# Fetching one gather tile of every 32nd group on SyncE, row by row

## The diff under test

In groups 48, 80, ..., 400 (twelve of them) the last of the four tiles is no longer gathered by GpSimd. SyncE loads the group's 512 source indices into one partition, and then, four rows in each of the 32 groups before, reads one index at a time into a register and issues a plain DMA of that one 1 KB row, into one of four buffers that lie in memory unused by then. VectorE multiplies the keys of such a group, and makes its messages, in two instructions: three tiles from the ring, one from the buffer apart.

```diff
@@ -29,6 +29,9 @@
 XBUFS = 4
 ATTRS = 4
 LAG = 5
+SIDES = 4
+SIDE_EVERY = 32
+SIDE_START = 16
 NEAREST, FURTHEST, SETTLED, FALL = 3, 18, 125, 7
 BIG = 1.0e6
 HALF_WINDOW, BASE, STRAYS, FIRST, OPEN = range(5)
@@ -93,6 +96,18 @@
 
         return 2 * c - (c >= CH)
 
+    def is_side(g):
+
+        return g > SIDE_START and (g - SIDE_START) % SIDE_EVERY == 0
+
+    def side_of(g):
+
+        return (g - SIDE_START) // SIDE_EVERY - 1
+
+    def rows_landed(g):
+
+        return sum(TILES - is_side(h) for h in range(g % RINGS, g + 1, RINGS)) * 16
+
     def odd_copies(c):
 
         return c - (c >= CH)
@@ -131,7 +146,7 @@
         hot = sb("hot", [P, HOTS, TILES, P])
         hotT = sb("hotT", [P, 2, GROUP], BF16)
         q_near = sb("q_near", [P, QROWS, dim], BF16)
-        feats = sb("feats", [3, 2, FEATS, GROUP], BF16)
+        feats_side = sb("feats_side", [33, 2, FEATS, GROUP], BF16)
         prod = sb("prod", [P, GROUP])
         msg = sb("msg", [P, MSGS, TILES, MW])
         score = sb("score", [P, TILES * HEADS])
@@ -162,8 +177,11 @@
         rstd = sb("rstd", [P, LATE])
         late = sb("late", [1, 1])
 
+        feats = feats_side[0:3, :, :, :]
+        side_idx = feats_side[32:33, 0, :, :].rearrange("p f e -> p (f e)").bitcast(I32).rearrange("p (a e) -> p a e", a=2)
         x_in = hot[:, 0:XBUFS, :, :]
         x_last = prod[:, 0:dim]
+        side = early_xT[:, :, :].rearrange("p a (b d) -> p (a b) d", d=2 * dim)
         place_rows = hotT[0:3, :, :].rearrange("r s e -> r (s e)").bitcast(I32)[:, 0:G]
         stray_row = msg[0:1, 1, :, :].rearrange("p t m -> p (t m)")[:, 0:G]
         late_y = prod[:, 0:LATE * dim].rearrange("p (w d) -> p w d", d=dim)
@@ -239,6 +257,8 @@
         q_in = [sem(f"q_in{i}") for i in range(QROWS)]
         attr_in = [sem(f"attr_in{i}") for i in range(ATTRS)]
         kv_in = [sem(f"kv_in{i}") for i in range(RINGS)]
+        side_idx_in = [sem(f"side_idx_in{i}") for i in range(2)]
+        side_in = [sem(f"side_in{i}") for i in range(SIDES)]
         go = sem("go")
         attr_tr = sem("attr_tr")
         attrT_ok = sem("attrT_ok")
@@ -402,9 +422,33 @@
             sp.wait_ge(x_pad, 1)
             sp.dma_start(x_res[0:LAST_NODES, WIN - 1, :], x[(WIN - 1) * P:n_nodes, :]).then_inc(x_res_in, 16)
 
+            def load_side_indices(k):
+                first = (SIDE_START + (k + 1) * SIDE_EVERY) * GROUP
+                sp.dma_start(side_idx[0:1, k % 2, :], src[first:first + GROUP].rearrange("(p e) -> p e", p=1))\
+                    .then_inc(side_idx_in[k % 2], 16)
+
+            def load_side_rows(k, i):
+                per_step = P // SIDE_EVERY
+                if i == 0:
+                    sp.wait_ge(side_idx_in[k % 2], (k // 2 + 1) * 16)
+                    if k >= SIDES:
+                        sp.wait_ge(msg_ok, SIDE_START + (k - SIDES + 1) * SIDE_EVERY + 1)
+                    else:
+                        sp.wait_ge(kv_mm, products_of(CHX))
+                for p in range(i * per_step, (i + 1) * per_step):
+                    edge = p * TILES + TILES - 1
+                    node = sp.value_load(side_idx[0:1, k % 2, edge:edge + 1], min_val=0, max_val=n_nodes - 1)
+                    sp.dma_start(side[p:p + 1, k % SIDES, :], kv_table[bass.ds(node, 1), :])\
+                        .then_inc(side_in[k % SIDES], 16)
+
             def load_group(g):
 
                 nonlocal bases
+                k, i = divmod(g - SIDE_START, SIDE_EVERY)
+                if i == SIDE_EVERY - 4 and SIDE_START + (k + 2) * SIDE_EVERY < G:
+                    load_side_indices(k + 1)
+                if k >= 0 and SIDE_START + (k + 1) * SIDE_EVERY < G:
+                    load_side_rows(k, i)
                 load_attr(g)
                 if g % FEATS == FEATS - 1 and 2 <= (g + 1) // FEATS <= (G - 1) // FEATS:
                     load_feats((g + 1) // FEATS)
@@ -549,7 +593,7 @@
                 if g == RINGS - SPARE:
                     pool.wait_ge(near_stored, 16)
                     pool.wait_ge(unturned, 1)
-                for t in range(TILES):
+                for t in range(TILES - is_side(g)):
                     follow_tensor(g, t)
                     if g < EARLY_GROUPS:
                         nc.gpsimd.indirect_dma_start(
@@ -1079,10 +1123,16 @@
                     dve.wait_ge(kv_even, CH + g + 1)
                     dve.wait_ge(kv_odd, odd_copies(CH + g) + 1)
                 else:
-                    dve.wait_ge(kv_in[u], (g // RINGS + 1) * TILES * 16)
+                    dve.wait_ge(kv_in[u], rows_landed(g))
                 tiles = prod[:, :].rearrange("p (t d) -> p t d", d=dim)
-                nc.vector.tensor_tensor(tiles, kv[:, u, :, 0:dim],
-                                        psE[:, g % 2, :].rearrange("p (t d) -> p t d", d=dim), ALU.mult).then_inc(ke, 1)
+                edges = psE[:, g % 2, :].rearrange("p (t d) -> p t d", d=dim)
+                n = TILES - is_side(g)
+                last = nc.vector.tensor_tensor(tiles[:, 0:n, :], kv[:, u, 0:n, 0:dim], edges[:, 0:n, :], ALU.mult)
+                if is_side(g):
+                    k = side_of(g)
+                    dve.wait_ge(side_in[k % SIDES], (k // SIDES + 1) * P * 16)
+                    last = nc.vector.tensor_tensor(tiles[:, n, :], side[:, k % SIDES, 0:dim], edges[:, n, :], ALU.mult)
+                last.then_inc(ke, 1)
                 meanwhile(0)
                 dve.wait_ge(ke, g + 1)
                 dve.wait_ge(q_sel, g + 1)
@@ -1102,9 +1152,17 @@
 
             def messages(g):
                 dve.wait_ge(exp_ok, g + 1)
-                nc.vector.tensor_tensor(per_head(msg[:, g % MSGS, :, 0:dim]), per_head(kv[:, g % RINGS, :, dim:2 * dim]),
-                                        exp_scores(g).unsqueeze(3).to_broadcast([P, TILES, HEADS, DH]),
-                                        ALU.mult).then_inc(msg_ok, 1)
+                n = TILES - is_side(g)
+                last = nc.vector.tensor_tensor(per_head(msg[:, g % MSGS, 0:n, 0:dim]),
+                                               per_head(kv[:, g % RINGS, 0:n, dim:2 * dim]),
+                                               exp_scores(g)[:, 0:n, :].unsqueeze(3).to_broadcast([P, n, HEADS, DH]),
+                                               ALU.mult)
+                if is_side(g):
+                    last = nc.vector.tensor_tensor(per_head(msg[:, g % MSGS, n:TILES, 0:dim]),
+                                                   per_head(side[:, side_of(g) % SIDES:side_of(g) % SIDES + 1, dim:2 * dim]),
+                                                   exp_scores(g)[:, n:TILES, :].unsqueeze(3)
+                                                   .to_broadcast([P, 1, HEADS, DH]), ALU.mult)
+                last.then_inc(msg_ok, 1)
 
             def load_windows(g, n):
 
```

## What the kernel has to compute

```python
# x: 6250 x 128, src and dst: 206250 node numbers (dst sorted), edge_attr: 206250 x 128
def reference(x, src, dst, edge_attr_128, WQ, WK, WV, WE):
    Qh, Kh, Vh = (x @ WQ), (x @ WK), (x @ WV)          # each N x 8 heads x 16
    Eh = edge_attr_128 @ WE                            # edges x 8 x 16
    score = einsum('ehd,ehd,ehd->eh', Kh[src], Qh[dst], Eh) / sqrt(16)
    score = exp(clip(score, -5.0, 5.0))
    msg = Vh[src] * score[:, :, None]
    wV = segment_sum(msg, dst)                         # N x 8 x 16
    Z = segment_sum(score, dst)
    return layernorm(x + (wV / (Z[:, :, None] + 1e-06)).reshape(N, 128))
```

## The kernel as it stood

| | us |
|---|---|
| time, median of 3 runs (lowest to highest) | 2053.64 (2052.85 to 2054.27) |
| the profiled execution's own time | 2052.79 |
| its span | 2051.0 |
| TensorE matmul busy | 1525.8 (74%) |
| VectorE busy | 1488.9 (73%) |
| ScalarE busy | 1386.8 (68%) |
| GpSimd busy | 1530.8 (75%) |
| software queue (gathers): 76864 packets, 209.29 MB | 35.9% of 16 engines' span |
| hardware queue: 203746 packets, 144.18 MB | 25.7% of 16 engines' span |
| mean granted TensorE clock, share of full | 0.892 |

### One profiled run, no edit

How to read it: one execution, slowest core, us unless ns; L and a number is a source line. 1 busy time by engine, 2 the same in 40 slices (tenths; PEclk the granted TensorE clock), 3 DMA queues, 4 the chain that set the end, 5 groups by cost and what they waited for, 6 DMA issues and landing times.

```text
span 2051.0 us, 40006 instructions
## 1 busy us (share of the span) xinstructions
PE 1525.8 (74%) x10440; PEld 1270.7 (62%) x10441; DVE 1488.9 (73%) x3809; ACT 1386.8 (68%) x3716; POOL 1530.8 (75%) x1629
## 2 busy tenths in 40 slices
PE   7687878778786777777776767767776777777674
PEld 6566766666665666666665556556565666666564
DVE  5587778788787776777677677767776776777676
ACT  5587777777776676666666666666666666666663
POOL 6777777777777777777777777777777777777774
PEclk9999899999999898898889989988989998889887
DMA  9678666666666666565666656656565665665562
GB/s 292 205 198 236 176 177 173 180 174 180 172 180 166 168 172 168 163 174 167 166 167 171 167 164 171 169 167 168 165 171 162 172 170 161 169 170 167 164 171 79
DMA packets 281410, 356.31 MB, mean 174 GB/s; under 512 B 144640, under 2 KB 177615, under 8 KB 281186
## 3 DMA queue, kind: packets, MB, share of 16 engines
q0 software_dynamic: 76864, 209.29, 35.9%
q1 hardware_dynamic: 203746, 144.18, 25.7%
q10 hardware_dynamic: 576, 0.26, 0.0%
HBM read 337.59 MB, written 15.97 MB: 172 GB/s over the span
## 4 chain that ended last, share of the span: by engine, by line
PE 25%; issue 21%; DVE 18%; POOL 18%; DMA 10%; DVEq 8%; ACT 0%; SPq 0%; POOLq 0%; ACTq 0%
POOL kv L560 18%; PE psW L712 13%; DMA kv<-kv_table,src_idx 9%; DVEq L286 6%; DVE msg L1105 6%; PE psE L691 5%; DVE acc L1121 4%; DVE prod L1089 3%; PE psT L675 3%; DVEq L1121 2%; PE psF L683 1%; PE psE L635 1%; DVE score L1094 1%; DVE newton L1159 1%; PE psQ L701 0%
## 5 line engine op out<-in xcount | busy, mean ns | idle before, releaser
L560 POOL DMA_INDIRECT kv<-kv_table,src_idx x1580 | 1495.0, 946 | 486.2 <-issue 423.5
L712 PE MATMUL psW<-msg,hot 128*128 128x136 f32 x3224 | 542.3, 318 | 481.7 <-DVE msg L1105 480.2
L712 PEld LDWEIGHTS psW<-msg,hot 128*128 128x128 f32 x3224 | 465.2, 216 | 530.2 <-issue 506.9
L1084 DVE TENSOR_TENSOR prod<-kv,psE 128x512 f32<-128x512 f32 x403 | 275.8, 684 | 373.1 <-issue 184.4
L851 ACT ACTIVATE hot<-iota,local 128x128 f32<-128x128 f32 x1612 | 508.7, 386 | 0.0
L691 PE MATMUL psE<-w_e,attrT 128*128 128x128 f32 x3224 | 502.1, 302 | 0.0
L691 PEld LDWEIGHTS psE<-w_e,attrT 128*128 128x128 f32 x3224 | 423.4, 205 | 107.0 <-issue 107.0
L873 ACT ACTIVATE psW<-clipped 128x32 f32<-128x32 f32 x403 | 81.1, 201 | 575.2 <-DVE clipped L1100 568.0
L1121 DVE TENSOR_TENSOR acc<-psW,acc 64x136 f32 x806 | 238.0, 295 | 106.9 <-PE psW L712 97.9
L856 ACT ACTIVATE hot<-hot,one 128x512 f32<-128x512 f32 x403 | 291.0, 722 | 13.1
L1089 DVE TENSOR_TENSOR prod<-prod,psQ 128x512 f32<-128x512 f32 x403 | 277.4, 688 | 12.7
(11 more groups left out here) (118 smaller groups left out, 542.2 us busy)
## 6 DMA issues: line engine op xcount, KB each, us to landing
attr<-in_edge_attr_dram SPq DMA_DIRECT2D x403, 256.0 KB
kv<-kv_table,src_idx POOLq DMA_INDIRECT x1580
q_near<-q_table SPq DMA_DIRECT2D x403, 32.0 KB
kv_table<-kv SPq DMA_DIRECT2D x12, 512.0 KB, 5.1
q_table<-q_stage SPq DMA_DIRECT2D x12, 384.0 KB, 3.1
hot<-in_x_dram SPq DMA_DIRECT2D x12, 256.0 KB, 5.4
xT<-in_x_dram SPq DMA_DIRECT2D x8, 384.0 KB
out_dram<-xT SPq DMA_DIRECT2D x45, 64.0 KB
```

The lines of the kernel that those rows point to most:

```text
L560: nc.gpsimd.indirect_dma_start(out=kv[:, g % RINGS, t, :], out_offset=None, in_=kv_table, in_offset=bass.IndirectOffsetOnAxis(ap=src_idx[: ...
L712: last = nc.tensor.matmul(psW[:, g % 2, 0:MW], hot[:, g % HOTS, t, :], msg[:, g % MSGS, t, :], start=(t == 0), stop=(t == TILES - 1))
L1084: nc.vector.tensor_tensor(tiles, kv[:, u, :, 0:dim], psE[:, g % 2, :].rearrange("p (t d) -> p t d", d=dim), ALU.mult).then_inc(ke, 1)
```

## On the chip

The kernel now needs 32.7% more time.

| | before | after |
|---|---|---|
| time, median, us (lowest to highest of 8 runs) | 2053.96 (2052.83 to 2055.36) | 2725.06 (2722.44 to 2728.6) |
| ratio, with 95% interval | | 1.3269 (1.3254 to 1.3283) |
| span of the profiled execution, us | 2051.0 | 2727.0 |
| gathers on GpSimd | 1612 | 1600 |
| mean granted TensorE clock, share of full | 0.892 | 0.768 |

What follows compares the result with a forecast made beforehand. GpSimd was taken to bound the kernel, with SyncE at 4.4 to 4.7 us a group under its 5.0 us; 2053.6 - 15.0 = 2038.6 us, with a little lost 2039.5 us, range 2035 to 2066 us.

Steps and rivals of the forecast that it cites:

- the limit: GpSimd bounds the kernel end to end: 1612 gathers of 1.25 us make 2015 of 2051 us; 5.0 us a group.
- the price of a row: On SyncE, a row costs 0.75 to 0.8 us, so 3.0 to 3.2 us for four rows in each group.
- The register load: On SyncE, part of a row's price: reading one index into a register costs 0.28 us.
- Some 0.1 us of address and gaps: On SyncE, part of a row's price: address work and gaps together cost some 0.1 us.
- the issue itself: On SyncE, part of a row's price: issuing the single-row transfer costs about 0.24 us.
- The rival of the prediction: SyncE at 0.95 us a row, 5.3 us a group, paces groups 16 to 399: near 2170 us; chance of slower 0.30.
- 12 gathers: On GpSimd, taking 12 gathers away saves 12 x 1.25 = 15.0 us, all of it on the path.
- SyncE's own work: Before the change SyncE serves 403 groups in about 1910 us, waits 1311 us, so works 1.4 to 1.5 us a group.
- VectorE's extra instructions: On VectorE, the 24 extra instructions come in groups that have room.
- the groups up to 125: TensorE and VectorE catch up at 4.2 to 4.5 us a group; slightly slower SyncE harmlessly uses about 13 us of margin.

## Looking back

### Why the prediction was wrong

The prediction was 2039.5 us, with a range of 2035 to 2066 us; measured were 2725 us. It held GpSimd, at 5.0 us for each group of edges, for the limit, and SyncE, at 4.4 to 4.7 us with the four one-row transfers added to its own work, for just fast enough. The second is where it failed: SyncE needed 6.60 us.

**The main cause.** SyncE's instruction stream became the limit. It needs 1.28 us for each row, four rows in each group, on top of 1.5 us of its own work: 6.60 us for each of 384 groups. By an estimate from these times it could afford about (2053.6 - 145 - 46) / 384 = 4.85 us before the kernel gets slower; in the trace of the kernel before, its attribute loads for the same groups lie 4.82 us apart. It issues the attribute loads late, so TensorE waits for them (733 us), and GpSimd, whose lead over TensorE is limited, waits for TensorE. With the same small transfers at fixed addresses, which leaves out only the reading and checking of the indices and the address arithmetic, the kernel took 2038.6 us; with SyncE's work kept, GpSimd gathering every tile and VectorE's instructions whole again, it took 2721 us (one execution). With the bounds check alone left out, SyncE's period fell to 5.50 us and the time to 2301 us (one execution).

**The step that failed: the price of a row.** It was put at 0.75 to 0.8 us and measured 1.28 us. Two terms were too small:
- The register load was taken as 0.284 us, from one sample at the end of the kernel before. Its median was 0.494 us, and 48 of 1536 loads were as short as the sample. The trace of the kernel before held a second load of one value, at 0.471 us, which the prediction did not use. That is 0.2 us of the missing 0.5 us.
- "Some 0.1 us of address and gaps" stood for six gaps and three small instructions (37, 29 and 18 ns). The median durations of a row's six instructions make 0.99 us together, their means 1.01 us, and the rest up to 1.28 us is gaps of 30 to 50 ns between instructions, 0.27 us a row. So the gaps and the three small instructions took 0.35 us where 0.1 us was allowed. That is the other half of the missing 0.5 us; the issue itself, put at 0.24 us, took 0.26 us. The trace of the kernel before shows such gaps between the load, check and branch of the same sample (31 to 57 ns), and in four back-to-back loads of q with 0.41 us of recorded work in each (start, us, merged):

```profile
101.60 1.97 SPq L329 DMA_DIRECT2D q_near<-q_table  x4
```

An error of 0.5 us for each row is 2.0 us for each group, or 768 us over 384 groups. That is more than the whole loss of 671 us, because the first part of it only used up the waiting that SyncE had.

**A smaller miss: the limit.** SyncE was measured against GpSimd's 5.0 us a group. Its own limit was nearer 4.8 us (the 4.82 and 4.85 us above), since the stages behind the gathers had to catch up: at 150 us of the kernel before, GpSimd had issued the gathers of 27 groups and TensorE's edge products were through 13.

**The rival of the prediction** was of the right kind (SyncE paces groups 16 to 399), but priced a row at 0.95 us and ended at 2170 us. It charged only what goes beyond 5.0 us a group; 145 + 384 x 5.3 + 46 = 2226 us would be the estimate by the times measured here. The range stopped at 2066 us, though the sum of 4.4 to 4.7 us a group lay within 12% of the 5.0 us, with its largest term from a single sample.

**What held.** GpSimd paced the kernel before, and 12 gathers were forecast to be worth 12 x 1.25 = 15.0 us: two kernels that relieve SyncE, one with fixed addresses and one with four indices read by one load and unchecked, took 2038.6 us, 14.2 and 14.3 us less than the 2052.9 us of the kernel before in the same round. With half as many rows, two in each group, it took 2045.8 us, 7.1 us less, where 6 x 1.25 = 7.5 us were due. SyncE's own work of 1.4 to 1.5 us a group was right, and VectorE's extra instructions cost nothing that shows. The prediction feared for the groups up to 125, where the stages behind GpSimd catch up at 4.2 to 4.5 us a group: with 4.3 us of work for SyncE in each group (four indices by one load) nothing was lost there.

**Not a cause.** The granted TensorE clock fell from 0.892 to 0.768, and an edge product took 363 ns instead of 302. TensorE stood idle for 735 us in front of its transposes meanwhile. With the indices read four at once, which touches SyncE alone, the clock was back at 0.895, and without the check alone it was 0.839; it follows the starving and does not make it. The chip's two levels of the clock (1.2 and 2.4 GHz) alternate in the trace, as between 200 and 300 us, where 0.69 was granted on average with TensorE busy 74% of the time.

### What to carry to other kernels

An engine that only issues transfers has a capacity too, and busy shares don't show it: add up its instructions and a gap for each, per round of the loop, and compare that with the round's time less its waits. Price a term that occurs thousands of times from many samples in the same surroundings, never from one; when the sum ends within some 10% of the limit, the range must reach the state beyond it. In this kernel row-by-row issue at register addresses paid in two forms: two rows a group, read singly and checked (7.1 us won), and four rows a group, with the indices read by one load and unchecked (14.3 us won). Four rows a group read singly lost 671 us with the check and 250 us without it. Four indices by one load with the check was not run.

### What the runs showed of the hardware

- A register load of one value from on-chip memory took SyncE 0.49 us (median), but 0.28 us when it came some 3 us after a load of eight values: 48 of 1536 (and once 15 us after one, the sample in the kernel before), at the same places in every run that read the indices singly with four rows a group. Reading from partition 0 instead of 32 changed nothing. The page DMA: Bandwidth & Descriptors of the Trainium skill, section "Latency and other measured facts", gives about 0.6 us as the floor of a `tensor_load`; 1504 of the 1536 loads of the changed kernel took less (the shortest 0.274 us), and the measurement decides.
- Eight adjacent values took 0.71 us in one load, four values 16 bytes apart 1.05 us (0.86 to 0.88 us when it came next after the load of eight, 48 of 384). The runs do not separate whether the distance or the order makes the four dearer than the eight.
- A one-row transfer of 1 KB took SyncE 0.23 to 0.26 us to issue (medians of three runs), a load of attributes over 128 partitions 0.37 us. Of the 1.28 us that a row cost in the changed kernel, 1.0 us lay in the instructions and gaps around its issue.
